# Both cross attentions over stacks of two sequences in one stream of heads, and semaphore clears by range

## The chip, the cores and the metric

One core of a Trainium2 chip runs the whole program. The metric is the device time of one execution in microseconds. Times and rows of the trace are in microseconds from the start of the span unless marked ns. TensorE is PE in the profile (PEld its weight loads), VectorE DVE, ScalarE ACT, GpSimd POOL, SyncE SP; SPq and the like are the engines' own instruction queues.

## What is computed

x is 8 sequences (B) of 256 tokens (L) by 128 features (P); ctx has the same shape. Four layers, each a cross attention and a feed-forward, are added to x in turn. Two of the attentions are ordinary softmax attentions of x over ctx with a bias on every projection. In layer 2 it has 8 heads of 16, inside a block whose self-attention is masked to the diagonal; in layer 3 it has 16 heads of 8 and a mask on the keys:

```python
qh = (x @ wq.T + bq).reshape(Bx, N, H, d).transpose(0, 2, 1, 3)
kh = (memory @ wk.T + bk).reshape(Bx, -1, H, d).transpose(0, 2, 1, 3)
vh = (memory @ wv.T + bv).reshape(Bx, -1, H, d).transpose(0, 2, 1, 3)
a = softmax(einsum('bhnd,bhmd->bhnm', qh, kh) / sqrt(d))
ca = einsum('bhnm,bhmd->bhnd', a, vh).transpose(0, 2, 1, 3).reshape(Bx, N, Cx)
ca = ca @ mha_out_w.T + mha_out_b
```

Layer 3 calls it as `x = x + L3_xattn(layernorm(x), ctx, ctx, mask)`, with `score = where(mask, score, -10000)` ahead of the softmax.

## The kernel before, in words

The program is written engine by engine: each stage is one or more `nc.Block()`s, with a program for every engine in it and a barrier at its end, and semaphores within. Nothing schedules: the order on each engine is the order in the code. The stages run one after the other (`LAYERS`): in layer 2 `stage_self_attention`, `stage_attention_8`, `stage_relu_ffn`; then all of that layer's semaphores are cleared in a block of GpSimd's (`Kit.retire_semaphores`, L100, one `sem_clear` each); then `stage_fourier`, `stage_attention_16` and the experts.

Both attentions are `stage_cross_attention` (L1672). Scores are made in one pass of bf16 matmuls: q and k are each split into three bf16 parts (high, middle, low), and the six products that matter are put into the rows of one contraction, a *stack*. For a head of D channels a stack has R = 6D rows of parts, in q's stack three rows for the negated row maxima (also split in three) against ones in k's, and three more for the mask in the 16-head stage. Maxima come from a first pass S = q'k (queries on the partitions, L1938), reduced by VectorE (L1877). Then the pass E (L1948), keys on the partitions, has the maxima in it as three rows, so that ScalarE's Exp (L1908) gives the probabilities straight away; they meet the values in L1924, which also sum the denominator.

A stage has three blocks.

1. `norm_and_transpose`: normalises (16 heads only) and transposes all 16 tiles, and loads ctxT.
2. The entry. For four sequences at a time, TensorE projects q, k and v into all eight banks (L1817 to L1821); VectorE adds biases (L1793 to L1800); ScalarE casts high and middle (L1769, L1772), VectorE subtracts (L1805, L1808). SP writes every part as often as a slot of the stack needs it, 24 transfers (L1742), and waits for all of them; then it loads the stacks of the first three sequences (`load`, L1713), of R+3 or R+6 rows, one sequence each. GpSimd clears the six stack buffers first (L1757) and `val` (L1761, L1762). The 16-head stage also makes three parts of the mask on 8 partitions (L1781 to L1786).
3. The stream. A *slot* works at three sequences: S of sequence s, E and values of s-1, output of s-2. In every slot the engines go through the heads h in step. S has two banks (`BS`), E two, the values two, the output and the transposed maxima one each. Once half of a sequence's maxima are there, VectorE splits them (L1850 to L1856), TensorE turns them (L1963), VectorE copies them out (L1860), and SP writes them to DRAM (L2006), waits, and reads them into the three rows (L2008). SP also reloads a stack when its buffer is free. In the 16-head stage it first loads four experts (L1137).

The waits that matter in TensorE's slot are these:

```python
pe.wait_ge(stacked[s % RING], (i + s // RING) * 32 + 32)
have(pe, mx_r, b * H + h + 1 - len(BS))
pe.wait_ge(nrow[h // HB][e % RING], (i + e // RING) * 16 + 16)
have(pe, ex_r, b * H + h + 1 - len(BE))
```

## Time and profile before

| | us |
|---|---|
| median of 3 runs (1464.49 to 1465.40) | 1464.67 |
| profiled execution | 1464.97 |
| its span | 1462.7 |
| 8-head stage, entry (its first two blocks) | 38.0 |
| 8-head stage, stream | 89.2 |
| 16-head stage, entry | 75.9 |
| 16-head stage, stream | 162.3 |
| last work of layer 2 to first of the next | 4.6 |

Busy over the span: PE 1104.7 us (76%), DVE 1052.6 (72%), ACT 632.9 (43%), POOL 638.0 (44%). A busy share is a mean over stages with different limits, so the table above cuts the span into stages; what holds a stage is read from the wait that ends last in it. A name such as L_qs stands for both stages' tiles (L2_qs and L3_qs), the buffer numbers being left out.

### The profile page before, as it was taken

What the parts mean: (1) busy time and instruction counts of PE and PEld (TensorE: products, weight loads), DVE (VectorE), ACT (ScalarE), POOL (GpSimd) and SP (SyncE); (2) the same over time, 40 slices, a digit from 0 to 9 for tenths busy, and PEclk for the clock granted to TensorE, in tenths of its full rate; (3) what the DMA queues carried; (4) which work ended last, traced back from release to release, by engine and by line L of the source; (5) the groups of instructions that cost most, each with busy time, mean ns of one, the idle gap of its engine ahead of it and who ended that gap; (6) DMA issues with size and microseconds to landing.
All of it is one profiled execution on the core that took longest, in us unless ns stands there. A gap on an engine that the chain in (4) does not pass through costs nothing. (4 is left out here: it accounts for less than half of the span.)

```text
span 1462.7 us, 21512 instructions
## 1 busy us (share of the span) xinstructions
PE 1104.7 (76%) x6671; PEld 810.4 (55%) x6674; DVE 1052.6 (72%) x2674; ACT 632.9 (43%) x1486; POOL 638.0 (44%) x752
## 2 busy tenths in 40 slices
PE   3773589999998699999247847431788848799997
PEld 3551356777776577888234525320344436588886
DVE  3547737666667798999857853693677568999987
ACT  1335557666664343443034522111455625354543
POOL 1210127766678395666330026360000057566664
PEclk9886689999999699999768979565799968899999
DMA  4150000000000011111072200018221011101112
GB/s 141 57 204 0 30 1 1 1 2 1 2 1 1 1 47 47 51 44 51 1 232 89 70 1 1 29 60 217 73 53 54 3 58 51 36 30 51 33 33 65
DMA packets 63019, 70.31 MB, mean 48 GB/s; under 512 B 8330, under 2 KB 45203, under 8 KB 62044
## 3 DMA queue, kind: packets, MB, share of 16 engines
q1 hardware_dynamic: 62924, 69.14, 15.5%
q8 instruction: 48, 0.79, 0.2%
q14 instruction: 47, 0.39, 0.1%
HBM read 54.47 MB, written 15.43 MB: 48 GB/s over the span
## 5 line engine op out<-in xcount | busy, mean ns | idle before, releaser
L1228 POOL CAST e_h_high<-e_h 128x512 fp32r<-128x512 f32 x288 | 256.2, 920 | 155.2 <-ACT e_h L1403 152.5
L1294 DVE TENSOR_TENSOR e_h_low<-e_h,e_h_high 128x512 fp32r<-128x512 f32 x288 | 253.4, 937 | 20.8 <-POOL e_h_high L1228 12.5
L1908 ACT ACTIVATE L_prob<-bank 128x512 f32<-128x512 f32 x192 | 112.5, 602 | 127.6 <-PE bank L1948 126.3
L1403 ACT ACTIVATE e_h<-bank,w_L_b 128x512 f32<-128x512 f32 x160 | 108.7, 691 | 116.4 <-PE bank L1427 116.3
L1877 DVE TENSOR_REDUCE L_nmax<-bank 128x2 f32<-128x512 f32 x192 | 123.1, 684 | 26.7 <-PE bank L1938 25.6
L1012 ACT ACTIVATE ca_prob<-ca_sm,ca_mx 128x128 f32<-128x128 f32 (+1 forms) x256 | 113.6, 447 | 58.1 <-DVE ca_mx L940 58.0
L1938 PE MATMUL bank<-L_ks,L_qs 128*128 128x256 bf16 x384 | 81.4, 299 | 58.4 <-DMA L_ks<-L_stack 48.9
L884 POOL TENSOR_SCALAR ca_prob<-ca_prob,ca_rden 128x128 f32<-128x128 f32 x128 | 77.9, 609 | 105.3 <-DVE ca_rden L950 105.3
L1403 ACT ACTIVATE e_h<-bank 128x512 f32<-128x512 f32 x128 | 76.2, 600 | 101.6 <-PE bank L1427 94.2
L885 POOL TENSOR_SCALAR ca_prob<-ca_prob,ca_rden 128x256 f32<-128x256 f32 x128 | 118.7, 928 | 0.0
L1425 PE MATMUL bank<-e_x_high,e_first_high 128*128 128x512 f32 x288 | 115.0, 399 | 1.9 <-ACT e_h L1403 1.9
L1426 PE MATMUL bank<-e_x_low,e_first_high 128*128 128x512 f32 x288 | 114.5, 398 | 0.0
L1427 PE MATMUL bank<-e_x_high,e_first_low 128*128 128x512 f32 x288 | 114.3, 397 | 0.0
L1438 PE MATMUL bank<-e_h_high,e_second_low 128*128 128x512 f32 x288 | 113.5, 394 | 0.2 <-POOL e_h_high L1228 0.2
L1439 PE MATMUL bank<-e_h_high,e_second_high 128*128 128x512 f32 x288 | 112.9, 392 | 0.0
L1990 POOL COPY L_val<-L_all_v 128x256 f32 (+1 forms) x16 | 6.6, 424 | 229.9 <-PE bank L1924 176.7
L936 DVE CUSTOM_DVE_ANT_0 ca_sm<-bank,ca_bar 128x128 f32<-128x128 f32 (+1 forms) x256 | 75.7, 352 | 29.3 <-PE bank L1080 29.3
L1442 PE MATMUL bank<-e_h_low,e_second_high 128*128 128x512 f32 x288 | 80.8, 400 | 13.0 <-DVE e_h_low L1294 13.0
L1948 PE MATMUL bank<-L_qs,L_ks 128*128 128x256 bf16 x384 | 74.5, 281 | 9.9 <-DMA L_qs<-L_maxima 7.6
L1938 PEld LDWEIGHTS bank<-L_ks,L_qs 128*128 128x128 bf16 x384 | 31.3, 102 | 90.2 <-DMA L_ks<-L_stack 49.3
L946 DVE COPY ca_pT<-bank 128x768 f32<-128x768 f32 x64 | 61.2, 956 | 23.3 <-PE bank L1091 23.0
L1442 PEld LDWEIGHTS bank<-e_h_low,e_second_high 128*128 128x128 f32 x288 | 55.0, 191 | 28.1 <-DVE e_h_low L1294 17.0
(347 smaller groups left out, 2460.9 us busy)
## 6 DMA issues: line engine op xcount, KB each, us to landing
e_gate_row<-e_gate_rows SPq DMA_DIRECT2D x64, 256.0 KB, 3.1
L_stack<-L_parts SPq DMA_DIRECT2D x48, 256.0 KB, 3.6
e_raw<-in_L_W SPq DMA_DIRECT2D x20, 256.0 KB, 3.4
L_qs<-L_stack SPq DMA_DIRECT2D x8, 432.0 KB
L_ks<-L_stack SPq DMA_DIRECT2D x8, 432.0 KB
L_qs<-L_stack SPq DMA_DIRECT2D x8, 396.0 KB
L_ks<-L_stack SPq DMA_DIRECT2D x8, 396.0 KB
e_raw<-in_L_up_w SPq DMA_DIRECT2D x8, 256.0 KB, 6.2
```

Source lines behind the costliest of these rows:

```text
L885: ins = nc.gpsimd.tensor_scalar(prob[r][:, o, P:3 * P], prob[r][:, o, P:3 * P], rden[r][:, o, 1:2], None, ALU.mult)
L1012: ins = nc.scalar.activation(prob[r][:, o, a:b], sm[u % NSM][:, o, a:b], ACT.Exp, bias=mx[r][:, o, j:j + 1], scale=1.0, accum_out=den[r][: ...
L1228: nc.gpsimd.tensor_copy(h_high[n % 2][:, c, :], h[n % 2][:, c, :]).then_inc(high_r, 1)
L1294: nc.vector.tensor_tensor(h_low[n % 2][:, c, :], h[n % 2][:, c, :], as_f32(h_high[n % 2][:, c, :]), ALU.subtract).then_inc(low_r, 1)
L1403: nc.scalar.activation(h[n % 2][:, c, :], k.bank[UPS[(4 * n + c) % NU]][:], act_fn, bias=w["L3_b1"][:, u:u + 1] if bias else 0.0).then_inc ...
L1425: nc.tensor.matmul(hidden, high, x_high[kind][:, i % 2, :], start=True, stop=False)
L1426: nc.tensor.matmul(hidden, high, x_low[kind][:, i % 2, :], start=False, stop=False)
L1427: nc.tensor.matmul(hidden, low, x_high[kind][:, i % 2, :], start=False, stop=True).then_inc(up_ps, 1)
L1438: nc.tensor.matmul(out, low, h_high[n % 2][:, c, :], start=(c == 0), stop=False)
L1439: nc.tensor.matmul(out, high, h_high[n % 2][:, c, :], start=False, stop=False)
L1442: ins = nc.tensor.matmul(out, second_high[:, e, c * P:(c + 1) * P], h_low[n % 2][:, c, :], start=False, stop=(c == 3))
L1877: nc.vector.tensor_reduce(nmax[s % RING][:, 2 * h:2 * h + 2], k.bank[BS[h % 2]][:].rearrange("p (t l) -> p t l", t=2), AX.X, ALU.max, nega ...
```

## The change

Each attention becomes one block. A stack now holds two sequences (2L = 512 columns to a head), and the buffers, three pairs for 8 heads and two for 16, are allocated in the stage before, where ScalarE clears them by copying a zero:

```diff
+def stacks(k, tag, rows, width, ring, memory):
+    k.stack[tag] = tuple([k.sb(f"{tag}_{n}{j}", [P, 2 * width], BF16, memory) for j in range(ring)] for n in ("qs", "ks"))
+    k.cleared[tag] = k.sem(f"{tag}_cleared")
+    k.cleared_from[tag] = 96 if rows > 96 else 0
+def clear(k, act, tag, side, ring):
+    dst = k.stack[tag][side][ring][k.cleared_from[tag]:P, :].bitcast(F32)
+    k.nc.scalar.copy(dst, k.w["zero"][k.cleared_from[tag]:P, 0:1].to_broadcast(list(dst.shape))).then_inc(k.cleared[tag], 1)
...
+            @block.scalar
+            def _(act):
+                for at in range(6):
+                    clear(k, act, "L2", at % 2, at // 2)
```

The six above are in `stage_self_attention`. Two of the 16-head stage's four stand ahead of and behind ScalarE's loop in `stage_fourier`, the other two in slot 0 of the attention. The semaphores go by ranges:

```diff
-                for s in self.sems[since:]:
-                    pool.sem_clear(s)
+                numbers = sorted(s.num for s in self.sems[since:])
+                first = 0
+                for n in range(1, len(numbers) + 1):
+                    if n == len(numbers) or numbers[n] != numbers[n - 1] + 1:
+                        pool.sem_clear(range(numbers[first], numbers[n - 1] + 1))
+                        first = n
```

In the attention only sequences 0 and 1 are prepared ahead of the first score. `PREPARED` says in which slot, and at which heads, q and k of the others are projected and biased; `STACKED` ahead of which slot SP's program has a pair's transfers. A part is written to DRAM once for q and once for k, and the six slots of a stack are read from there by three transfers a side:

```diff
-    SLOTS = (0, 0, 0, 1, 1, 2), (0, 1, 2, 0, 1, 0)
-    RING = 3
-    BS, BE, BV, B_MAX, B_OUT = (2, 3), (5, 6), (7, 0), 1, 4
+    RUNS = (0, 0, 3), (3, 0, 2), (5, 0, 1)
+    RUNS = RUNS, tuple((slot, 3 - c, c) for slot, _, c in RUNS)
+    BS, BE, BV, B_OUT, B_MISC = (0, 1, 2), (3, 4), 5, 6, 7
+    FIRST_HALF, SECOND_HALF = (HB + 2, 3) if H > 8 else (HB + 1, 1)
+    if H > 8:
+        PREPARED = {0: {2: (1, 3), 3: (5, 7)}, 1: {4: (5, 8)}, 2: {5: (5, 8)}, 3: {6: (5, 8)}, 4: {7: (5, 8)}}
+        STACKED = {1: 1, 3: 2, 5: 3}
+    else:
+        PREPARED = {0: {2: (0, 1), 3: (2, 3)}, 1: {4: (2, 3), 5: (4, 6)}, 2: {6: (3, 6)}, 3: {7: (3, 6)}}
+        STACKED = {1: 1, 2: 2, 4: 3}
...
+                def to_stack(m):
+                    for n in range(3):
+                        for b in (2 * m, 2 * m + 1):
+                            low_is_here(sp, b) if n == 2 else sp.wait_ge(part_r[n], b + 1)
+                        for side in range(2):
+                            sp.dma_start(parts_in_dram[m, (n, 2 - n)[side], :, side], parts[m % 2][:, n, side, :, :].rearrange("p b t -> p (b t)")).then_inc(parts_out[n], 16)
+                    own_rows(m)
+                    for n in range(3):
+                        sp.wait_ge(parts_out[n], 32 * (m + 1))
+                    for side in range(2):
+                        rows_in(sp, m, side)
```

For sequences 2 to 7 GpSimd makes the two subtractions of the split (`split`), after a slot's copy of `val` and its share of the output bias; for 0 and 1 VectorE does. ScalarE has the casts at these places of its slot, and issues the maxima's transfers itself, from SBUF straight into the three rows:

```diff
+                def split(b):
+                    p, at = parts[b // 2 % 2], b % 2
+                    pool.wait_ge(part_r[0], b + 1)
+                    pool.wait_ge(qk_r, 2 * b + 2)
+                    nc.gpsimd.tensor_tensor(pair(rest[at]), pair(qk[at]), p[:, 0, :, b % 2, :], ALU.subtract).then_inc(rest_r, 1)
+                    pool.wait_ge(part_r[1], b + 1)
+                    nc.gpsimd.tensor_tensor(p[:, 2, :, b % 2, :], pair(rest[at]), p[:, 1, :, b % 2, :], ALU.subtract).then_inc(part_r[2], 1)
...
+                def maxima(b, half):
+                    m, c = b // 2, b % 2
+                    act.wait_ge(nt_r, b * 2 + half + 1)
+                    rows = qs[m % RING][R:R + 3, :].rearrange("r (h c t q) -> r h c t q", h=H, c=2, t=T2)
+                    for t in range(T2):
+                        act.dma_start(rows[:, half * HB:(half + 1) * HB, c, t, :], nT[half][c][t:6 * HB:T2, :]).then_inc(nrow[half][c], 16)
...
+                        if h == 0:
+                            for b in PREPARED.get(s - 1, {}) if s >= 2 else ():
+                                middle(b)
+                        if h == H - 1:
+                            for b in PREPARED.get(s, {}):
+                                high(b)
+                                if s == 0:
+                                    middle(b)
```

S has three banks, the values one; the projections of q and k and the turned maxima share bank 7, each waiting for the one before to be read. The all_v additions are at four heads of slot 0. The maxima are turned at heads `FIRST_HALF` and `SECOND_HALF`. An expert's weights are loaded behind stack 1 (two) and stack 2 (two). The slots are no longer in a loop.

How the rows move, at three places. The first is SP at the start of the 8-head stream, where L_stack is the DRAM stack, L_nT the turned maxima and L_maxima their copy in DRAM. Before:

```order
L1713 DMA L_qs<-L_stack 99x2048
L1713 DMA L_ks<-L_stack 99x2048
L1713 DMA L_qs<-L_stack 99x2048
L1713 DMA L_ks<-L_stack 99x2048
L1728 UNCONDITIONAL_BRANCH
L1996 UNCONDITIONAL_BRANCH [waits barrier_Pool_Activation_PE_DVE_SP_release]
L2006 DMA L_maxima<-L_nT_a 24x128 [waits L2_nT]
L2008 DMA L_qs<-L_maxima 3x1024 [waits L2_nwrote0]
L2006 DMA L_maxima<-L_nT_b 24x128 [waits L2_nT]
L2008 DMA L_qs<-L_maxima 3x1024 [waits L2_nwrote0]
```

Now, the end of the first pair (L_parts_of_pairs is the DRAM copy of the parts; two transfers of the high parts stand ahead):

```order
L1813 DMA L_parts_of_pairs<-L_parts 32x4x512 [waits L2_part1]
L1813 DMA L_parts_of_pairs<-L_parts 32x4x512
L1813 DMA L_parts_of_pairs<-L_parts 32x4x512 [waits L2_first_low]
L1813 DMA L_parts_of_pairs<-L_parts 32x4x512
L1804 DMA L_qs<-in_stack_fill 3x2x2048
L1789 DMA L_qs<-L_parts_of_pairs 48x2x2048 [waits L2_parts_out2,L2_parts_out1,L2_parts_out0]
L1789 DMA L_qs<-L_parts_of_pairs 32x2x2048
L1789 DMA L_qs<-L_parts_of_pairs 16x2x2048
L1789 DMA L_ks<-L_parts_of_pairs 48x2x2048
L1789 DMA L_ks<-L_parts_of_pairs 32x2x2048
L1789 DMA L_ks<-L_parts_of_pairs 16x2x2048
```

SP's chain of maxima is gone. The 24 transfers of parts that stood ahead of the rows before are six for each pair now, followed by the pair's own three rows and six transfers back.

The second is ScalarE from the last cast of the 8-head entry to its second slot. Before:

```order
L1772 ISA [waits L2_rest]
L1772 COPY L_parts<-L_rest 128x512
L1766 REGISTER_ALU
L1766 COMPARE_AND_BRANCH
L1728 UNCONDITIONAL_BRANCH
L2041 UNCONDITIONAL_BRANCH [waits barrier_Pool_Activation_PE_DVE_SP_release]
L1908 ACT_TABLE_LOAD
L1908 ACTIVATE L_prob<-bank 128x512 [waits L2_e_ps] x7
L1899 COPY L_out<-bank 128x256 [waits L2_pv_ps]
L1908 ACTIVATE L_prob<-bank 128x512 [waits L2_e_ps]
```

Now:

```order
L1998 COPY L_xT<-bank 128x512 [waits L2_xT_ps] x3
L2017 DMA L_qs<-L_nT_a 3x4x128 [waits L2_nT]
L2017 DMA L_qs<-L_nT_a 3x4x128
L2006 CAST L_parts<-L_qk 128x2x256 [waits L2_qk]
L2010 CAST L_parts<-L_rest 128x2x256 [waits L2_rest]
L2006 CAST L_parts<-L_qk 128x2x256 [waits L2_qk]
L2010 CAST L_parts<-L_rest 128x2x256 [waits L2_rest]
L2045 ACT_TABLE_LOAD
L2045 ACTIVATE L_prob<-bank 128x512 [waits L2_e_ps] x2
L2017 DMA L_qs<-L_nT_b 3x4x128 [waits L2_nT]
L2017 DMA L_qs<-L_nT_b 3x4x128
L2045 ACTIVATE L_prob<-bank 128x512 [waits L2_e_ps] x5
```

The table load and the first exponentials stand behind the casts of sequences 2 and 3 and the maxima's transfers; before they opened a block of their own.

The third is GpSimd at the clears. Before:

```order
L1572 UNCONDITIONAL_BRANCH
L97 UNCONDITIONAL_BRANCH [waits barrier_Pool_Activation_PE_DVE_SP_gather]
L100 ISA x53
L96 UNCONDITIONAL_BRANCH
L714 UNCONDITIONAL_BRANCH [waits barrier_Pool_Activation_PE_DVE_SP_gather]
```

Now:

```order
L1588 UNCONDITIONAL_BRANCH
L98 UNCONDITIONAL_BRANCH [waits barrier_Pool_Activation_PE_DVE_SP_gather]
L104 ISA
L97 UNCONDITIONAL_BRANCH
L722 UNCONDITIONAL_BRANCH [waits barrier_Pool_Activation_PE_DVE_SP_gather]
```

Fifty-three clears became one.

## Rows read from the trace of the kernel before

**Rows 1.** Windows by stage: window, its us, busy us (count) per engine, PEclk, DMA share, GB/s
```profile
730.10:768.10 38.00, 16.26 (x80) 14.36 (x80) 21.43 (x44) 13.43 (x21) 12.98 (x14) 0.68 0.73 226
768.10:857.30 89.20, 69.42 (x608) 40.09 (x608) 63.99 (x184) 43.12 (x88) 2.49 (x6) 0.92 0.18 64
941.00:1016.90 75.90, 17.60 (x80) 14.33 (x80) 50.92 (x100) 12.13 (x20) 29.93 (x18) 0.63 0.46 127
1016.90:1179.20 162.30, 126.77 (x1152) 69.97 (x1152) 104.56 (x248) 82.78 (x168) 2.60 (x6) 0.93 0.19 51
```

**Rows 2.** Timeline, 8-head stage up to the first score (start us, us)
```profile
731.31 0.59 ACT L812 COPY L_xnT<-bank 128x512 f32<-128x512 f32 x1 [21.55 <-PE bank L820]
735.45 1.22 PE L1817 MATMUL bank<-L_xnT,w_L_wq 128*128 128x256 f32 x2 [1.61 <-DMA L_ctxT<-in_ctxT]
762.90 0.34 SPq L1713 DMA_DIRECT2D L_qs<-L_stack  x1
768.15 1.04 PE L1938 MATMUL bank<-L_ks,L_qs 128*128 128x256 bf16 x4 [20.09 <-DMA L_ks<-L_stack]
```

**Rows 3.** Timeline, 16-head stage up to the first score
```profile
951.93 11.63 POOL L1757 MEMSET L_qs<- 128x4096 bf16 x3 [4.21 <-POOLq L778]
963.74 10.75 DVE L1786 TENSOR_SCALAR L_mpart<-L_mfloat 8x256 bf16<-8x256 f32 x3
980.76 20.75 SPq L1742 DMA_DIRECT2D L_stack<-L_parts  x24
1016.92 1.03 PE L1938 MATMUL bank<-L_ks,L_qs 128*128 128x256 bf16 x4 [28.85 <-DMA L_ks<-L_stack]
```

**Rows 4.** Groups by form in the entry of the 8-head stage (busy us, mean ns)
```profile
L1793 DVE TENSOR_SCALAR L_qk<-bank,w_L_bq 128x256 f32<-128x256 f32 x8 | 3.8, 480 | 1.3 <-PE bank L1818 1.2
L1805 DVE TENSOR_TENSOR L_rest<-L_qk,L_parts 128x512 f32<-128x512 f32 x8 | 5.0, 685 | 0.0
L1769 ACT CAST L_parts<-L_qk 128x512 f32 x8 | 4.9, 618 | 8.8 <-DVE L_qk L1797 8.8
```

**Rows 5.** DMA view, 762.8 to 770 us in 40 slices
```profile
GB/s 0 0 0 0 0 114 114 23 23 46 91 205 273 273 250 273 273 296 364 296 250 250 273 296 387 273 273 250 273 250 432 341 296 250 250 273 296 387 273 273
```

**Rows 6.** Windows: slot 0 and a steady slot of 8 heads, a steady slot of 16
```profile
768.10:776.40 8.30, 5.58 (x20) 1.54 (x20) 6.74 (x18) 0.00 (x0) 0.00 (x0) 0.50 0.43 174
831.50:840.98 9.48, 7.76 (x77) 4.83 (x76) 7.85 (x23) 5.38 (x11) 0.35 (x1) 1.00 0.01 3
1080.09:1097.88 17.79, 14.78 (x146) 8.71 (x146) 12.93 (x31) 10.38 (x21) 0.43 (x1) 1.00 0.22 55
```

**Rows 7.** Waits in three steady slots of the 16-head stage (us, times, longest)
```profile
DVE L_nmax L1877 <- PE bank L1938: 4.8, 6, 0.8
PE bank L1924 <- ACT L_prob L1908: 3.3, 3, 1.1
```

**Rows 8.** Groups: POOL's tensor_tensor (860 to 916 us), and the page's costliest of DVE
```profile
L1584 POOL TENSOR_TENSOR rf_t<-rf_y,w_L_vecs 128x512 f32<-128x512 f32 x4 | 4.9, 1267 | 0.1
L1294 DVE TENSOR_TENSOR e_h_low<-e_h,e_h_high 128x512 fp32r<-128x512 f32 x288 | 253.4, 937 | 20.8 <-POOL e_h_high L1228 12.5
```

**Rows 9.** Around the semaphore clears (window), start of the 16-head stage's norm (timeline)
```profile
916.20:920.80 4.60, 0.00 (x0) 0.00 (x0) 0.03 (x1) 0.00 (x0) 0.00 (x0) 0.50 0.00 0
941.12 1.64 DVE L272 BATCH_NORM_STATS2 nt_six<-x_stream 128x6 f32<-128x128 f32 x8 [0.33 <-PEq L713]
```

**Rows 10.** Timeline: table load; SP's transfers of score maxima, 16-head stage
```profile
765.99 1.28 ACT L1908 ACT_TABLE_LOAD   x1 [10.18 <-PEq L1728]
1025.22 0.34 SPq L2006 DMA_DIRECT2D L_maxima<-L_nT_a  x1
1034.05 0.25 SPq L2008 DMA_DIRECT2D L_qs<-L_maxima  x1
1079.84 0.31 SPq L2006 DMA_DIRECT2D L_maxima<-L_nT_a  x1
1081.45 0.24 SPq L2008 DMA_DIRECT2D L_qs<-L_maxima  x1
```

More of the change, by code:

```diff
@@ L706, in stage_fourier @@
     TURNS = B // S
+    k.raw["e3"], k.raw_in["e3"] = [k.sb(f"e3_raw{j}", [P, 2, 512], F32, k.rest) for j in range(4)], k.sem("e3_raw")
+    stacks(k, "L3", 54, 16 * L, 2, k.attention3)
     with ExitStack() as local:
@@ new lines, in stage_cross_attention @@
+        xT, ctxT = sb("xT", [P, NT, P])[0], sb("ctxT", [P, B, L])[0]
+        xn = sb("xn", [P, NT, P])[0] if norm else stream
+        six, two, rstd = (sb(n, s)[0] for n, s in (("six", [P, NT, 6]), ("two", [P, NT, 2]), ("rstd", [P, NT])))
+        qk, rest, parts = sb("qk", [P, 2 * L], c=2), sb("rest", [P, 2 * L], c=2), sb("parts", [P, 3, 2, 2, L], BF16, 2)
+        if masked:
+            mrow, mfloat, mpart = sb("mrow", [B // 2, 2 * L], U8)[0], sb("mfloat", [B // 2, 2 * L])[0], sb("mpart", [B // 2, 3, 2 * L], BF16)[0]
@@ new lines, in _ @@
+                if norm:
+                    order = Order(k, pool, "pool")
+                    for j, t in enumerate(groups_of):
+                        pool.wait_ge(stats, n0 + j + 1)
+                        rstd_on_pool(k, order, two[:, t, 1], rstd[:, t], t.stop - t.start).then_inc(rs, 1)
+                    order.close()
+                for j, x in enumerate(val):
+                    nc.gpsimd.memset(x[:, :, :, 0:1], 1.0)
+                    nc.gpsimd.memset(x[:, :, :, 1:32], 0.0).then_inc(val_r, 1)
@@ L2036, in _, with normalised @@
[L2036 to L2038 removed]
+                def normalised(tiles):
+                    for t in tiles:
+                        if t in (0, T):
+                            v.wait_ge(rs, n0 + t // T + 1)
+                        ins = ts(xn[:, t, :], stream[:, t, :], two[:, t, 0:1], rstd[:, t:t + 1], ALU.subtract, ALU.mult)
+                        if t % T == T - 1:
+                            ins.then_inc(xn_r, 1)
@@ new lines, in first_rests, with first_lows @@
+                def first_rests(b):
+                    v.wait_ge(part_r[0], b + 1)
+                    order.mark(tt(pair(rest[b]), pair(qk[b]), parts[0][:, 0, :, b, :], ALU.subtract))
+                    order.settle()
+                    v.sem_inc(first_rest, 1)
+                def first_lows(b):
+                    v.wait_ge(part_r[1], b + 1)
+                    tt(parts[0][:, 2, :, b, :], pair(rest[b]), parts[0][:, 1, :, b, :], ALU.subtract).then_inc(first_low, 1)
+                for c in range(2):
+                    nc.vector.memset(nparts[c][:], 0.0)
@@ new lines, in _ @@
+                if norm:
+                    for t in groups_of:
+                        ln_stats(k, order, stream[:, t, :], six[:, t, :], two[:, t, :], lambda ins: ins.then_inc(stats, 1))
+                    normalised(range(0, T))
+                if masked:
+                    mask_parts()
+                for b in range(2):
+                    queries(b)
+                    keys(b)
+                for b in range(2):
+                    first_rests(b)
+                for b in range(2):
+                    first_lows(b)
@@ new lines, in turn_maxima, with values @@
+                def turn_maxima(b, half):
+                    pe.wait_ge(np_r, b * 2 + half + 1)
+                    misc_free("max", b, half)
+                    nc.tensor.transpose(k.bank[B_MISC][:].bitcast(BF16)[0:2 * NB * HB, 0:P], flat(nparts[b % 2][:]), w["ident_bf"][:]).then_inc(nt_ps, 1)
+                def values(b, g):
+                    pe.wait_ge(ex_r, b * H + 4 * g + 4)
+                    if b * G + g >= 1:
+                        pe.wait_ge(o_ev, b * G + g)
+                    for t in range(T2):
+                        for h in range(4 * g, 4 * g + 4):
+                            r = 32 * (h % 4)
+                            ins = mm(k.bank[BV][r:r + 32, 0:L], val[b % 2][:, t, h, :], prob[h % NP][:, t, :], start=(t == 0), stop=(t == T2 - 1), tile_position=(0, r))
+                    ins.then_inc(pv_ps, 1)
```

640 lines of the change are left out of this document (326 added, 314 removed).

## Prediction

> **What bounds the kernel now.** I first cut the span into stages with the windows view [rows 1]. The 8-head cross attention has an entry of 38.0 us (730.1 to 768.1) in which no score is computed, and a stream of 89.2 us. The 16-head one has an entry of 75.9 us (941.0 to 1016.9) and a stream of 162.3 us. The change lives in these 365 us.
>
> Next I read the timeline of each entry for what ends last. Both end on the same wait: the first score matmul at 768.15 and 1016.92 waits for the stack to come back from DRAM, TensorE having idled 20.1 and 28.9 us [rows 2, 3]. Ahead of that lies a serial line: the parts of all 8 sequences are made, written in 24 transfers whose issue alone spans 20.8 us, awaited together, and only then loaded. In the 16-head stage the line starts late as well: three 8x256 operations of VectorE took 10.75 us (3.6 each) while GpSimd ran its memsets of 3.9 us each [rows 3].
>
> Then the streams, by the window over one steady slot [rows 6]. The 8-head slot lasts 9.48 us with TensorE busy 7.76, VectorE 7.85, ScalarE 5.38; the 16-head slot 17.79 with 14.78, 12.93, 10.38. No engine is full: the slot is TensorE's program in order, with pauses for the others. The waits view over three 16-head slots shows two kinds [rows 7]: VectorE's maxima wait for scores (4.8 us, 1.6 a slot; two banks of scores are too few), and the last group of values in a slot waits for the last exponential (3.3 us, 1.1 a slot).
>
> **The change part by part.** The sum is made against the profiled execution, 1464.97 us beside a span of 1462.7; it stands 0.3 us above the median of 1464.67, so the two need no correction.
>
> *Entry of the 8 heads.* Only two sequences go ahead of the first score. Four transposes and one evacuation are done 1.8 us after the start (the evacuation at 731.31 took 0.59). All of ctxT landed within 5.3 us before [rows 2]; a quarter of the bytes should need about 3.3. The four projections then end at 5.9, and VectorE has both sequences' q and k at 7.0 (four of 0.48). Splitting is a chain between ScalarE (0.62 a cast) and VectorE (0.69 a subtraction) [rows 4]: high, rest, middle, low for two sequences, interleaved, ends at 10.3. The last part lands in DRAM 2.3 us later. A stack is now 96 rows of 8 KB on two sides, 1.57 MB. The old loads of 4 KB packets ran at about 280 GB/s once going [rows 5], which makes 5.6 us; with issue and latency (the old first 0.79 MB took 5.2 us in all, 762.90 to 768.15 [rows 2]) I take 7.7. First score at 20.4 instead of 38.0: **-17.6 us** (bounds -14 and -21).
>
> *Entry of the 16 heads.* GpSimd's six memsets are gone, the clears being ScalarE's in earlier blocks. Statistics of 4 and 12 tiles (8 took 1.64 us [rows 9], and their aggregates come to it), the normalisation of 4 tiles and five short mask operations bring VectorE to 9.7; the same chain then ends at 14.7, the parts land at 17.0, the stack at 24.8, and the stage begins 0.3 us later than its norm did. **-50.8 us** (bounds -42 and -56).
>
> *Stream of the 8 heads.* What left the entry is now inside. Slot 0 carries for VectorE 8 maxima, four additions for all_v and the q and k of sequences 2 and 3: I get 11.2 us against 8.3 before [rows 6]. Behind its last maxima, ScalarE's program has high and middle of sequences 2 and 3, and each middle waits for a GpSimd subtraction of 1.27 us [rows 8]. That chain runs to about 15.2, low of sequence 3 to 16.6, its write to 19.2, its stack to 27; before, slots 0 and 1 took 8.3 and 9.5, so 17.8. So slot 2 starts **9 us** later than it did. The first exponential also stands behind this chain, and behind the table load of 1.28 us that used to be covered [rows 10]; it comes at 16.5, which the wait for the stack hides. Slots 2 and 3 carry more preparation: 0.9 us each for TensorE and VectorE, plus ScalarE held for rests that GpSimd has not made, plus the misc bank that lets TensorE run ahead by one head only. I take 5 for these. The third score bank gives nothing here: TensorE's 7.76 busy, the gaps of issue between its groups and the wait of 1.1 at the slot's end already make up the 9.48. **+14 us** (bounds +3, if preparation is covered, and +22).
>
> *Stream of the 16 heads.* Slot 0 saves 1 us: the first E had to wait before, since the maxima's transfer lay behind the expert loads (written 1025.22, fetched only at 1034.05) [rows 10]; now ScalarE issues it, and the experts go behind stack 1. In the seven other slots the third bank takes the 1.6 us of [rows 7], in four of them preparation gives about 0.9 back, and ScalarE's hold some more: -4. Stacks 2 and 3 are written at the start of slots 3 and 5 and take some 13 us of 16, so they land in time. **-5 us** (bounds -18, all waits but the last going away, and +12).
>
> *Clears and the rest.* The 53 single semaphore clears become one. The window between the last work of the layer and the first of the next is 4.6 us, while a plain change of block costs 0.33 [rows 9]: **-3.8 us** (bounds -2 and -4). ScalarE's clears of 4096 words, at 0.62 per 512 at most 4.9 us each, sit in a block where ScalarE idled (21.6 us up to the row at 731.31; the six short ones, 14.9 at most) [rows 2] and around the Fourier stage. The last one starts behind that stage's last evacuation, beside four residual additions: between 0 and 4.9, and I take **+0.5 us**.
>
> Sum: -17.6 -50.8 +14 -5 -3.8 +0.5 = -62.7, or **1402 us**. If every part took its own bound the ends would be 1366 and 1440.
>
> *One rule against one row.* The row: 3.6 us for an 8x256 operation beside a GpSimd memset of 3.9, and 937 ns for VectorE's subtraction beside GpSimd casts where the same form takes 685 alone [rows 3, 4, 8]. So GpSimd's work can hold VectorE's. The Trainium skill, SBUF — State Buffer, section "Who interferes with whom", makes this an exclusive lock held for a whole instruction, against VectorE operations in two-port modes or with two SBUF inputs, and never against tensor_reduce; by that rule the maxima stay free but the splitting of maxima does not.
>
> **The rivals.**
> *A, the stream pays (1378).* The third bank removes more than one wait a slot and preparation fits the idle time (VectorE 12.93 of 17.79 [rows 6]): 8-head stream +3 and 16-head stream -18. For it: all engines have room. Against: TensorE's order is what fills the slot. -17.6 -50.8 +3 -18 -3.3 = -86.7.
> *B, GpSimd holds VectorE (1414).* GpSimd gets 12 subtractions of 1.27 us and 16 shorter operations in each stage; in each slot VectorE has two runs of four dependent 0.17 us operations (splitting maxima), of which several have two SBUF inputs. If half of the 28 operations in each stage stop such a run for half of 1.27, that is 9 us a stage, of which I let 12 in all reach the end. For it: the 3.6 us above; against: VectorE has slack. The rule of the skill named above points here.
> *C, stacks come late everywhere (1424).* If every second slot waits 3 to 4 us for its stack (6 refills), 22 us come back; and TensorE's clock falls with such idling: the granted clock was 0.92 over the stream, 0.50 (its level of 1.2 GHz) in slot 0 behind the idle entry, and 1.00 in the steady slots [rows 1, 6].
> *D, slower than before (1503).* The maxima no longer go by DRAM, but in 256-byte pieces straight into three rows, on the same transfer engines as stacks of 1.57 MB. A pair of such small transfers took 1.4 us each in a quiet slot and 8.8 for the first one behind expert loads [rows 10]. If one per sequence took 8.8, less 2.5 us of slack, in all 16 sequences, that is +101: 1503. It turns the sign from 3.9 us of wait a sequence. Against: only six stack loads of some 6 us and four expert loads run inside the streams.
>
> **How the numbers follow.** 0.49 for the forecast, 0.25 for A, 0.14 for B, 0.09 for C, 0.03 for D. The likeliest is 1402. The range runs from a little below A to a little above C, 1374 to 1426, leaving out D and the tails of the bounds. Chances: a measurement of this kernel tells about 0.2% (3 us) from no change. Faster takes all of A, B, C and the forecast save 0.01 for same: 0.96, 0.01, 0.03.
>
> **What would show it.** Right: first score about 20 us after the 8-head stage begins and 25 after the 16-head one; slot 2 of the 8 heads about 27 us after slot 0, TensorE waiting there on a stack; 16-head slots of 16.5 to 17.5; no row for scores waiting in VectorE; the gap around the clears about 1 us. Wrong: an entry above 25 or 33 us (the load's rate), 8-head slots under 9.3 or 16-head slots under 16 (A), runs of 0.17 us operations stretched beside GpSimd (B), TensorE waiting for a stack at more than two slots (C), or E waiting for maxima by more than 2 us a slot (D).

## The result

| | us |
|---|---|
| before, median of 4 runs on the same chip (1461.45 to 1465.40) | 1464.58 |
| changed, median of 4 runs (1476.01 to 1484.61) | 1484.18 |
| ratio, 95% interval | 1.0129 (1.0108 to 1.0150) |
| forecast, range | 1402.0 (1374 to 1426) |

The changed kernel is 1.3% slower; the forecast was 62.7 us faster, with a chance of 0.03 for slower. The profiled execution of the changed kernel took 1484.25 us, its span 1482.5, so 19.8 more than the span before. The windows view cuts it as [rows 1] did: entry and stream of the 8 heads, entry and stream of the 16 (window, its us, busy us and count of PE, PEld, DVE, ACT, POOL, then PEclk, DMA share, GB/s):

```profile
731.20:756.20 25.00, 7.20 (x24) 5.43 (x24) 4.43 (x10) 4.52 (x8) 1.06 (x4) 0.57 0.59 140
756.20:881.20 125.00, 84.91 (x664) 51.61 (x664) 72.35 (x201) 51.86 (x101) 22.29 (x28) 0.87 0.26 59
961.20:1000.90 39.70, 8.06 (x24) 5.38 (x24) 16.59 (x65) 11.82 (x10) 5.55 (x8) 0.53 0.51 93
1000.90:1199.30 198.40, 137.48 (x1208) 83.56 (x1208) 112.60 (x264) 88.17 (x180) 22.39 (x28) 0.87 0.32 50
```

Both entries are shorter than before (38.0 to 25.0, 75.9 to 39.7), both streams longer by 36 us (89.2 to 125.0, 162.3 to 198.4). TensorE's busy time grew by 15 and 11 us in the streams, with 56 matmuls more in each (projections and transposes that left the entry) and at a granted clock of 0.87 where it was 0.92 and 0.93; the rest is waiting. What it waits for, the timeline says: loads of the stacks as SyncE issues them, and the matmuls that waited for them (in square brackets the idle time and what ended it), first of the 8 heads, then of the 16:

```profile
744.14 1.92 SPq L1789 DMA_DIRECT2D L_qs<-L_parts_of_pairs  x3
746.10 1.87 SPq L1789 DMA_DIRECT2D L_ks<-L_parts_of_pairs  x3
756.21 0.61 PE L2160 MATMUL bank<-L_ks,L_qs 128*128 128x256 bf16 x2 [17.09 <-DMA L_ks<-L_parts_of_pairs]
789.68 0.56 PE L2160 MATMUL bank<-L_ks,L_qs 128*128 128x256 bf16 x2 [3.49 <-DMA L_ks<-L_parts_of_pairs]
809.19 0.61 PE L2176 MATMUL bank<-L_qs,L_ks 128*128 128x256 bf16 x2 [4.18 <-DMA L_qs<-L_nT_a]
...
979.55 2.29 SPq L1789 DMA_DIRECT2D L_qs<-L_parts_of_pairs  x3
981.88 2.10 SPq L1789 DMA_DIRECT2D L_ks<-L_parts_of_pairs  x3
1000.92 1.04 PE L2160 MATMUL bank<-L_ks,L_qs 128*128 128x256 bf16 x4 [20.49 <-DMA L_ks<-L_parts_of_pairs]
1025.28 2.17 SPq L1789 DMA_DIRECT2D L_qs<-L_parts_of_pairs  x3
1047.46 0.61 PE L2160 MATMUL bank<-L_ks,L_qs 128*128 128x256 bf16 x2 [10.97 <-DMA L_ks<-L_parts_of_pairs]
1095.54 0.61 PE L2160 MATMUL bank<-L_ks,L_qs 128*128 128x256 bf16 x2 [12.19 <-DMA L_ks<-L_parts_of_pairs]
1143.20 0.60 PE L2160 MATMUL bank<-L_ks,L_qs 128*128 128x256 bf16 x2 [12.44 <-DMA L_ks<-L_parts_of_pairs]
```

The forecast gave a load of 1.57 MB 7.7 us with issue and latency. From the first issue to the first score it took 12.1 us with 8 heads (744.14 to 756.21) and 21.4 with 16 (979.55 to 1000.92), although both have the same bytes in the same packets of 4 KB. The DMA view of that second load (979.5 to 1001 us, 40 slices: busy share of the 16 transfer engines in tenths, GB/s):

```profile
DMA  2026879989899799569687875979353545332120
GB/s 46 19 30 158 181 122 168 183 61 61 76 76 99 61 84 76 53 76 145 91 99 91 91 84 99 114 69 61 23 46 53 69 69 91 61 53 46 38 61 30
```

The engines are 70% busy or more for half of that time and, after a start of 120 to 180 GB/s, move mostly 60 to 100; before the change they moved about 280 [rows 5]. So they hold packets that don't get through. The rest of the account is small: the gap around the semaphore clears went from 4.6 to 1.2 us, and a slot that waits for no transfer and prepares no sequence lasts 10.20 us with 8 heads and 16.30 with 16 (9.48 and 17.79 before [rows 6]):

```profile
846.80:857.00 10.20, 7.88 (x81) 4.84 (x77) 7.70 (x23) 5.47 (x11) 1.10 (x2) 1.00 0.01 1
1111.50:1127.80 16.30, 14.42 (x146) 8.67 (x145) 12.90 (x31) 11.18 (x23) 3.37 (x4) 1.00 0.52 93
```

### The profile page after: what moved, and what is told of

The parts are those of the page before. It is cut to its first block and busy times, and to the rows that moved or that the text cites. A ratio compares the mean times of both kernels' runs of the same rounds, so it can differ in the third digit from the quotient of the medians.

```text
span 1482.5 us, 20537 instructions
## 1 busy us (share of the span) xinstructions
PE 1113.1 (75%) x6671; PEld 819.0 (55%) x6674; DVE 1015.8 (69%) x2638; ACT 655.8 (44%) x1496; POOL 640.9 (43%) x776
## 5 line engine op out<-in xcount | busy, mean ns | idle before, releaser
L1304 DVE TENSOR_TENSOR e_h_low<-e_h,e_h_high 128x512 fp32r<-128x512 f32 x288 | 253.6, 937 | 22.1 <-POOL e_h_high L1238 14.4
L1967 DVE TENSOR_REDUCE L_nmax<-bank 128x2 f32<-128x512 f32 x192 | 125.0, 681 | 101.7 <-PE bank L2160 100.9
L2176 PE MATMUL bank<-L_qs,L_ks 128*128 128x256 bf16 x384 | 80.6, 298 | 28.6 <-ACT L_prob L2045 13.9
L2160 PEld LDWEIGHTS bank<-L_ks,L_qs 128*128 128x128 bf16 x384 | 37.9, 106 | 95.7 <-DMA L_ks<-L_parts_of_pairs 79.2
L2113 PE MATMUL bank<-L_prob,L_val 128*32 128x256 f32 x768 | 52.3, 391 | 17.5 <-ACT L_prob L2045 17.5
```

The lines of the kernel that those rows point to most:

```text
L1304: nc.vector.tensor_tensor(h_low[n % 2][:, c, :], h[n % 2][:, c, :], as_f32(h_high[n % 2][:, c, :]), ALU.subtract).then_inc(low_r, 1)
L1967: nc.vector.tensor_reduce(nmax[s % 2][:, 2 * h:2 * h + 2], k.bank[BS[(s * H + h) % 3]][:].rearrange("p (t l) -> p t l", t=2), AX.X, ALU.ma ...
L2160: ins = mm(k.bank[BS[u % 3]][:, j * L:(j + 1) * L], q[:, at + j * P:at + (j + 1) * P], kk[:, at:at + L], start=True, stop=True)
```

## The experiments

In the tables "8" and "16" are the whole stages in us, from the stage's first work to the first of the next stage, and "load" is the first load of the 16-head stage, from its first issue to the first score. Before the change the stages took 127.4 and 238.2.

### Are the loads what was lost, and what makes them slow?

Four kernels on one chip (before: 1464.19). **no_refills** leaves out the loads of the parts of pairs 1 to 3 in both stages, so that their scores come out of cleared rows (for which the 8-head buffers are cleared whole).

```diff
-                    for side in range(2):
-                        rows_in(sp, m, side)
+                    if m == 0:
+                        for side in range(2):
+                            rows_in(sp, m, side)
```

> Leaves out the loads of the parts for the stacks of pairs 1 to 3 of both stages (their scores come out of cleared rows; the first pair's load stays). Theory L (the slow loads are what the stream lost): the three waits of 10.97, 12.19 and 12.44 us and one of 3.49 us go, and the two waits of 4.2 us for the turned maxima at pair boundaries of the 8-head stage go with them, 44 to 50 us in all: 1434 to 1440 us. Rival M (the streams are slow by their own chain of parts and maxima, and the loads only end last): the waits come back as waits for the parts or the maxima, and the time stays above 1465 us.

**whole_rows** and **padded** change where the parts lie in DRAM. With that the packets change too: in both, a row with 16 heads arrives in one packet of 16 KB where the change has four of 4 KB (238 and 235 packets in the first load, where the change has 525), so the 4 KB pieces that the expectation names for padded were not there.

```diff
-    parts_in_dram = nc.dram_tensor(..., [B // 2, 3, P // 4, 2, 4, 2 * L], BF16).ap()
+    parts_in_dram = nc.dram_tensor(..., [B // 2, 2, 3, P, 2 * L], BF16).ap()                     # whole_rows
+    parts_in_dram = nc.dram_tensor(..., [B // 2, 3, D, 2 * (H // 4) + 1, 4, 2 * L], BF16).ap()   # padded
```

> Changes only where the parts lie in DRAM: each side's rows whole and contiguous (16 KB a row with 16 heads, 8 KB with 8), not in 4 KB pieces that alternate between the sides. Theory S (the source's addresses set the rate: 90 GB/s where a row begins every 32 KB, 180 where every 16 KB): the rate doubles, the first load of the 16-head stage lands in 9 to 12 us instead of 21.4, its refills' waits of 11 to 12.4 us fall under 3, about 1440 us. Theory D (the destination: several pieces in a row to one partition, 4 with 16 heads, 2 with 8) : nothing changes, 21 us, 1480 to 1488 us.

> Rows of the parts in DRAM begin every 36 KB (16 heads) and 20 KB (8 heads) instead of 32 and 16, pieces of 4 KB within a row still one after another into one partition, and the two sides no longer alternate. Theory S (pitch of the source): first load of the 16-head stage in 9 to 13 us, about 1440 to 1450 us. Theory D (destination): 21 us as in the change, 1480 to 1488 us.

**one_load** writes a part once for each of its slots and loads a side in one transfer:

```diff
+    SLOTS = (0, 1, 2, 0, 1, 0), (2, 1, 0, 1, 0, 0)
...
-            for slot, first, count in RUNS[side]:
-                dst = (qs, ks)[side][r][slot * D:(slot + count) * D, :]...
+            dst = (qs, ks)[side][r][0:R, :].rearrange("r (g c) -> r g c", g=H // 4)
+            src = parts_in_dram[m, side].rearrange("n (d g) h c -> (n d) g (h c)", d=D)
```

> Writes each part once for every slot that it has (12 writes a pair instead of 6) and loads each side of a stack by one transfer over 96 or 48 partitions instead of three over 48, 32, 16 or 24, 16, 8. Theory F (few partitions, so few engines and destinations, in one transfer): the first load of the 16-head stage falls from 21.4 to 10 to 13 us, that of the 8-head stage from 12 to 7; with 6 more writes of 2 us of latency in parallel the time is about 1445 to 1455 us. Theory D or S: the rates stay at 90 and 180 GB/s and the time is 1484 or some us more, for the added writes.

| kernel | median us | ratio to before (95%) | 8 | 16 | load |
|---|---|---|---|---|---|
| the change | 1484.18 | 1.0129 (1.0108 to 1.0150) | 149.9 | 238.2 | 21.4 |
| no_refills | 1429.82 | 0.9757 (0.9740 to 0.9773) | 136.0 | 197.6 | 20.8 |
| whole_rows | 1481.15 | 1.0112 (1.0095 to 1.0128) | 149.3 | 234.6 | 20.5 |
| padded | 1481.74 | 1.0115 (1.0098 to 1.0132) | 151.3 | 234.5 | 19.3 |
| one_load | 1448.25 | 0.9895 (0.9869 to 0.9921) | 145.0 | 207.9 | 13.4 |

Without the three refills of each stage 54 us go, 13.9 with 8 heads and 40.6 with 16: more than the waits that name a stack (35.6 in the 16-head stage, 3.5 in the 8-head one), because the two waits of 4.2 and 4.35 us for turned maxima at pair boundaries go too (the longest for maxima is 1.5 us in no_refills). The waits make 47.6 us; the other 6.8 were not taken apart, and with them the time lies 4 us below the range of theory L. Theory L holds, rival M doesn't. In the change such a wait looks like this, ScalarE issuing the maxima while the stack's transfers, issued at 799.67 and 801.58, are under way; the matmul that needs the maxima starts only at 809.19, after 4.18 us:

```profile
799.67 1.86 SPq L1789 DMA_DIRECT2D L_qs<-L_parts_of_pairs  x3
801.58 2.33 SPq L1789 DMA_DIRECT2D L_ks<-L_parts_of_pairs  x3
...
801.42 0.73 ACTq L2017 DMA_DIRECT2D L_qs<-L_nT_a  x1
802.19 0.73 ACTq L2017 DMA_DIRECT2D L_qs<-L_nT_a  x1
```

The place in DRAM and the size of the packets are not the cause: whole_rows and padded lie within 3 us of the change (theory S falls). One wide transfer a side is much faster, although it adds six writes: the first load falls to 13.4 us, and the kernel is now faster than before. The ends of two first loads, of one_load and of spread, which comes next:

```profile
973.30 0.32 SPq L1789 DMA_DIRECT2D L_qs<-L_parts_of_pairs  x1
986.67 1.03 PE L2162 MATMUL bank<-L_ks,L_qs 128*128 128x256 bf16 x4 [14.25 <-DMA L_ks<-L_parts_of_pairs]
```

```profile
976.38 0.59 SPq L1790 DMA_DIRECT2D L_qs<-L_parts_of_pairs  x1
985.98 1.04 PE L2163 MATMUL bank<-L_ks,L_qs 128*128 128x256 bf16 x4 [10.46 <-DMA L_ks<-L_parts_of_pairs]
```

### The place of the rows on the partitions

A transfer over more rows also reaches farther over the partitions. Two kernels part these: **spread** (one_load) and **narrow_spread** (the change with its three narrow transfers) put the 48 rows of a 16-head stack on every second partition, 0 to 94, and the six added rows on 96 to 101. The matmuls read all 128 partitions anyway, and the others are cleared. With 8 heads (96 rows) nothing changes.

```diff
+    RB, EVERY = 96, 96 // R
...
-                dst = (qs, ks)[side][r][slot * D:(slot + count) * D, :]...
+                dst = (qs, ks)[side][r][slot * D * EVERY:(slot + count) * D * EVERY:EVERY, :]...
```

> one_load with the 48 rows of a 16-head stack on every second partition from 0 to 94 (the added rows on 96 to 101), the same bytes, packets, source and number of transfers. Theory W (what limits the load is how far its destinations lie apart over the partitions): the 16-head load falls from 10.5 us to about 7, entry and three refills gain 3 to 3.5 us each, 1435 to 1438 us. Theory E (the transfer engines or the source limit it): 10.5 us and 1446 to 1450 us as one_load.

> The change as it is, three narrow transfers a side with 4 KB pieces, but the rows of a 16-head stack on every second partition from 0 to 94. Theory W (what counts is how far apart the destinations of one transfer lie): the first load of the 16-head stage falls from 21.4 to 13 to 17 us and the refills' waits of 11 to 12.4 us to 4 to 8, 1455 to 1470 us. Theory N (what counts is the number of rows, so of pieces side by side, in one transfer: 24, 16 and 8): 20 to 21 us and 1480 to 1485 us.

**one_load_4k** takes the change's alternation of the sides in DRAM, and with it its packets of 4 KB, back into one_load:

> one_load with the two sides alternating in DRAM, so that rows come in pieces of 4 KB as in the change. If the wide transfer alone was the gain: first load of the 16-head stage in 10 to 11 us, 1448 us. If the longer contiguous rows had a part in it: 13 to 16 us, 1455 to 1465 us.

| kernel | median us | ratio to before (95%) | 8 | 16 | load |
|---|---|---|---|---|---|
| spread | 1435.63 | 0.9806 (0.9790 to 0.9823) | 146.1 | 194.3 | 9.6 |
| narrow_spread | 1442.93 | 0.9859 (0.9843 to 0.9876) | 150.5 | 196.8 | 11.7 |
| one_load_4k | 1467.69 | 1.0026 (1.0014 to 1.0038) | 152.7 | 218.4 | 14.0 |

narrow_spread is the sharpest result of the study. The same transfers, bytes, packets and source as in the change, at other partitions: 41 us less, the load 11.7 us instead of 21.4, more than theory W expected, and a kernel 1.4% faster than before. Its timeline, and its DMA view (979.5 to 1001 us, as for the change above):

```profile
979.48 2.29 SPq L1790 DMA_DIRECT2D L_qs<-L_parts_of_pairs  x3
981.81 2.10 SPq L1790 DMA_DIRECT2D L_ks<-L_parts_of_pairs  x3
991.21 1.04 PE L2161 MATMUL bank<-L_ks,L_qs 128*128 128x256 bf16 x4 [10.85 <-DMA L_ks<-L_parts_of_pairs]
```

```profile
DMA  0117798795897755543112000000000000000010
GB/s 0 46 40 124 225 267 213 191 206 130 267 259 206 183 175 206 122 122 91 53 46 46 30 0 0 0 0 0 0 0 0 0 0 0 0 0 0 0 30 0
```

Theory N (the number of rows in a transfer) falls. The spread also moved the added rows of maxima, ones and mask (from 48 to 96), which was not tried alone. But the first load, ahead of any maxima, already shows the effect, and slot_step_1 below has the added rows at 96, the 48 rows side by side, and the slowest load of all. one_load_4k came out beyond its upper case: with wide transfers the alternating layout costs 19.4 us, little of it in the first load (13.4 to 14.0). The entry up to the issue of that load took 21.9 us in place of 20.1 (the issues of its twelve writes span 7.66 us in place of 5.84), and the remaining loss, over eight writes and loads, was not taken apart. In the narrow transfers of the change the same layout cost 3 us at most (whole_rows).

What of the place counts: that rows are far apart, or which ones they are? Three kernels (one run each, before: 1461.61) load every slot of 8 rows by itself, twelve transfers a stack, with steps of 1, 4 and 8 partitions:

```diff
+    FIRST = (0, 8, 16, 24, 32, 40)    # step 1
+    FIRST = (0, 1, 2, 3, 32, 33)      # step 4
+    FIRST = (0, 1, 2, 3, 4, 5)        # step 8
...
+                dst = (qs, ks)[side][r][FIRST[slot]:FIRST[slot] + (count * D - 1) * EVERY + 1:EVERY, :]...
```

> The change with twelve transfers for a 16-head stack, one for each slot and side (8 rows, 4 pieces of 4 KB a row), rows side by side on the partitions as in the change. Twelve issues take 6 to 8 us. Both theories: as slow as the change or slower, first load 21 to 30 us, time 1484 to 1520 us.

> As slot_step_1, but the 8 rows of a slot on every fourth partition (slots beginning at 0, 1, 2, 3, 32 and 33). Both theories: much faster than slot_step_1, first load 10 to 14 us.

> As slot_step_4, but on every eighth partition (slots beginning at 0 to 5). Theory distance (the farther apart the rows of a transfer, the faster): 10 to 14 us, no slower than slot_step_4. Theory groups (rows 32 partitions apart, and rows of one block of four, go through the same port, as the port table of the Trainium skill's page SBUF — State Buffer has it; a transfer then reaches 4 ports here, 8 in slot_step_4, 2 in slot_step_1): slower than slot_step_4, 15 to 20 us, and faster than slot_step_1.

| kernel | us (one run) | 16 | load |
|---|---|---|---|
| slot_step_1 | 1488.99 | 242.7 | 26.2 |
| slot_step_4 | 1444.17 | 197.8 | 12.9 |
| slot_step_8 | 1458.21 | 214.0 | 16.4 |

The first scores of the three, in this order:

```profile
1005.69 1.04 PE L2164 MATMUL bank<-L_ks,L_qs 128*128 128x256 bf16 x4 [25.31 <-DMA L_ks<-L_parts_of_pairs]
```

```profile
992.18 1.03 PE L2164 MATMUL bank<-L_ks,L_qs 128*128 128x256 bf16 x4 [12.03 <-DMA L_ks<-L_parts_of_pairs]
```

```profile
993.85 1.03 PE L2164 MATMUL bank<-L_ks,L_qs 128*128 128x256 bf16 x4 [15.53 <-DMA L_ks<-L_parts_of_pairs]
```

Step 8 is farther apart than step 4 and slower, by 3.5 us a load and 14 us in all: theory distance falls, and theory groups forecast all three loads. These runs agree with the Trainium skill, SBUF — State Buffer, section "Door 1: The DMA port swizzle (why [64,N] ≈ [32,N])": four neighbouring partitions, and those 32 above them, share one of 16 ports. By its table a transfer reaches 2, 8 and 4 ports in the three kernels. An estimate from its 27.2 GB/s a port gives 1.57 MB 28.9, 7.2 and 14.4 us; measured 26.2, 12.9 and 16.4, the second bound from below by its twelve issues (8.4 us). The first lies below its estimate, so transfers behind one another overlap to some degree. The trace shows how the time goes with the partitions, and not the ports themselves. By the same table the change's transfers of 24, 16 and 8 rows reach 6, 4 and 2 ports, those of narrow_spread 8, 8 and 4, one_load 8 and spread 16; with 8 heads the narrow transfers (48, 32, 16 rows) reach 8, 8 and 4, the wide one 16. The measured loads fall in that order within each kind: 21.4, 11.7 (16 heads, narrow), 13.4, 9.6 (wide); 12.1, 8.6 (8 heads, narrow and wide).

Between the kinds the account is not complete. The same estimate, with the transfers one after another, gives 14.5, 8.4, 7.2 and 3.6 us for the loads with 16 heads, so 3 to 7 us stand on top, and narrow_spread (8, 8 and 4 ports) beats one_load (8), with the packets of 4 KB (one_load_4k, 14.0) as with those of 16. A rival for a part of the gain from narrow to wide is that small transfers keep fewer of the transfer engines at work: their mean busy share was 0.41 to 0.47 in the three loads by 8 rows, and 0.79 in that of one_load. It can't explain what separates those three, or narrow_spread from the change, as their transfers have the same rows and bytes.

### The clears, the stages one by one, and a better version

**clears_only** is the kernel before with the range clear alone (5 rounds, before: 1464.54):

> The kernel before with nothing but the range clear of the second layer's semaphores. By the two traces the gap goes from 4.6 to 1.2 us: 3.4 us less than before, 1460.8 us. Rival: something else in that gap (the barrier, VectorE's own start) takes the place, and the time is within 1 us of before.

1460.18 us, ratio 0.9968 (0.9954 to 0.9983): 4.4 us less by the medians, and the interval (2.5 to 6.7) holds the 3.4.

**mix** has the 8-head stage of before and the 16-head stage of one_load:

> The 8-head stage as it was before the change, the 16-head stage as in one_load. In one_load the 8-head stage took 145 us against 127.4 before. If the stages add up: 17 us less than one_load's 1448.3, 1431 us. Rival: stages disturb one another (memory held, the clock after the stage, a later start) and the time stays above 1438.

1436.00 us, ratio 0.9802 (0.9787 to 0.9817): 12.3 us less than one_load, not 17, so it lies between the two expectations. Its profiled run, 4.9 us above the median, has both stages longer: the 16-head one 211.5 us against 207.9 in one_load, the old 8-head one 131.4 against 127.4. Whether the stages disturb one another stays open. But the gain shows that the 8-head stage loses by the change even with wide loads.

**spread_early** moves the second pair's casts ahead of the turned maxima of slot 0 and puts an exponential of one column at the stage's start:

```diff
+                        if s == 0:
+                            for b, (_, k_at) in PREPARED[0].items():
+                                if h == k_at + 1:
+                                    high(b)
+                                    middle(b)
                         if s < B and h == min(FIRST_HALF + 2, H - 1):
                             maxima(s, 0)
```

> spread, with the second pair's first parts (high and middle of both sequences) in ScalarE's program right behind the head at which their keys are projected, not behind the turned maxima of slot 0, and with an exponential of one column at the stage's start. Theory C (these four casts with their two waits for GpSimd, and the load of the table of 1.28 us, hold up the first exponential: in the trace 768.33 to 775.13 without refills): the first exponential comes 5 to 6 us after the first E's start less, and the 8-head stage is 4 to 6 us shorter, the 16-head stage 3 to 6: 1426 to 1429 us. Rival P (slots 1 and 2 are slow by TensorE's level of 1.2 GHz and by their projections): under 2 us, 1433 to 1436 us.

1439.43 us, ratio 0.9825 (0.9805 to 0.9846), so nothing gained on spread. Theory C is right for the 8-head stage (146.1 to 141.0 us) and wrong for the 16-head stage (194.3 to 200.7). The timeline shows one wait that spread has not:

```profile
1004.41 1.50 ACTq L2020 DMA_DIRECT2D L_qs<-L_nT_b  x2
...
1005.04 0.49 SPq L1790 DMA_DIRECT2D L_qs<-L_parts_of_pairs  x1
1005.57 0.59 SPq L1790 DMA_DIRECT2D L_ks<-L_parts_of_pairs  x1
1006.21 2.76 SPq L1147 DMA_DIRECT2D e_raw<-in_L_W  x4
...
1015.76 0.61 PE L2183 MATMUL bank<-L_qs,L_ks 128*128 128x256 bf16 x2 [8.06 <-DMA L_qs<-L_nT_b]
```

With the parts ready earlier, the stack is issued at 1005.04 and four expert loads at 1006.21, beside the 12 KB of maxima at 1004.41, and E waits 8.06 us for these. In spread the stack was issued at 1010.92, 3.3 us behind the maxima (1007.66). So what was freed on ScalarE most likely came back as a collision of transfers; a kernel with the stack held back was not tried.

**spread_halves** loads each side in two transfers by columns, with a wait of its own ahead of the second half of the heads:

```diff
-                    for side in range(2):
-                        rows_in(sp, m, side)
+                    for half in range(2):
+                        for side in range(2):
+                            rows_in(sp, m, side, half)
...
+                            if h == HB and s % 2 == 0:
+                                second_half_landed(pe, s // 2)
```

> spread, with each side's load in two transfers by columns (first half of the heads, second half), and a wait of its own before the second half's scores. The first score then waits for half of the bytes: of loads of 8.5 us (8 heads) and 9.6 us (16 heads) 3 to 4 us less each, and the refills' last waits (0.8 us and 1 to 4 us) go: 1435.6 less 8 to 12, 1424 to 1428 us. Rival (the pieces of 4 and 8 KB instead of 8 and 16, and twice as many issues, take it back, or another wait ends last): 1433 us or more.

**all_of_16** puts it together, with the old 8-head stage:

> The 8-head stage as before the change, the 16-head stage with the wide loads, the spread rows, the early casts and the halves. mix gave 1436.0; the spread took 12.6 us off one_load, all of it in the 16-head stage by place; early casts 3 to 6 and halves 4 to 6 more: 1412 to 1418 us if they add up. Rival: the gains overlap, since a slot waits for one thing at a time: 1420 to 1425 us.

| kernel | median us | ratio to before (95%) | 8 | 16 |
|---|---|---|---|---|
| spread_halves | 1423.11 | 0.9718 (0.9701 to 0.9734) | 140.8 | 189.3 |
| all_of_16 | 1416.20 | 0.9673 (0.9656 to 0.9689) | old | 189.9 |

In spread_halves the first score of the 16-head stage comes 6.2 us after the first issue (970.46 to 976.70) instead of 9.6, and the time is a little below its range. all_of_16 is 3.3% faster than the kernel before and 4.6% faster than the change; its time is in the range, though the early casts add nothing to its 16-head stage (189.9 against 189.3), as above.

## Why the prediction was wrong

By its own terms, in us:

| term | forecast | measured |
|---|---|---|
| 8-head entry | -17.6 | -13.0 |
| 16-head entry | -50.8 | -36.2 |
| 8-head stream | +14 | +35.8 |
| 16-head stream | -5 | +36.1 |
| clears | -3.8 | -3.4 |
| ScalarE's clears, stage starts | +0.5 | +0.5 (what is left over) |
| sum | -62.7 | +19.8 |

- **The step that failed** is "The old loads of 4 KB packets ran at about 280 GB/s once going [rows 5], which makes 5.6 us", and with it the 7.7 us that both entries and the refills were given. It carried a rate over from one shape of destination (99 rows in one transfer) to another (48, 32, 16 or 24, 16, 8). The runs put 12.1 and 21.4 us in place of 7.7, and the partitions alone take the 21.4 to 11.7 (narrow_spread; slot_step_1, _4 and _8 show the same dependence). This one size sits in both entries (4.4 and 13.7 us of the 4.6 and 14.6 missed), and in six refills: no_refills gives 54.4 us back. The forecast with these two is 1402.0 + 18.1 + 54.4 = 1474.5; most of the other 9.7 us is the 8-head stream's own. The prediction's sign for it, a 16-head entry above 33 us, came: 39.7.
- **8-head entry, apart from the load**: the stack was to be issued after 12.7 us (20.4 less 7.7) and was issued after 12.9 (731.2 to 744.14). 16 heads: 17.1 and 18.4 (961.2 to 979.55). The chain of casts, subtractions and writes was priced well.
- **8-head stream**: without refills the stage takes 136.0, so 8.6 more than before. With the measured entry of -13.0 the stream costs +21.6 by itself, against the +14 of the forecast. Three sizes are short: slot 2 started 33.5 us after slot 0 (756.21 to 789.68, where 27 was forecast, 3.49 us of it on the stack) and 30.2 after it in no_refills; slot 2 itself then took 14.9 us in both kernels, 9.6 before, where all that slots 2 and 3 were given was 5 in sum; and steady slots last 10.20 us where 9.48 was to stay. ScalarE's casts ahead of the first exponential, with the table load, are worth some 5 of it (spread_early, 146.1 to 141.0).
- **16-head stream**: the mechanism that was to gain is there. In no_refills, slots 2 to 4, which prepare a sequence, last 17.0 us and the two behind them 16.34, where 17.8 was before and 16.5 to 17.5 forecast, and the stream comes to 158.4 us, so -3.9 against the forecast's -5. One part of it went the other way: slot 0 was to save 1 us and took 14.7 in place of 11.9. In the change this small gain was buried under three waits of 11 to 12.4 us, and slots 2 and 4 took 18.8. "So they land in time" is the sentence that fell with the rate.
- **Clears**: as forecast within 0.4, and alone 4.4 us by the medians.
- **Rival C** was the true one in kind: it gave six refills 3 to 4 us each. Three took 11 to 12.4, one 3.5, and two turned into waits for maxima of 4.2 and 4.35, in all 47.6 us where C had 22. Its clock came too: 0.87 over the streams, from 0.92 and 0.93. Its price left out the entries, where the slow load cost 18.1 more.
- **Rival D** was priced as a wait in every sequence. The collision exists (4.18 and 4.35 us, and 8.06 in spread_early), but only where a stack's load is in flight.
- **Rival A** did not come: no 8-head slot was under 9.3 us behind slot 0.
- **The bounds** were added up wrongly: every part at its own bound gives 1369 and 1446, not 1366 and 1440. The range doesn't rest on it.
- **Rival B** happened, but rarely. On the mean, the short operations that split the maxima took 167 to 231 ns in the 8-head stream, 168 to 172 before:

```profile
L1918 DVE CAST L_nparts<-L_nrest 128x8 bf16<-128x8 f32 x16 | 3.7, 231 | 0.5
L1914 DVE CAST L_nparts<-L_nmax 128x8 bf16<-128x8 f32 x16 | 3.1, 194 | 0.3
L1920 DVE TENSOR_TENSOR L_nparts<-L_nrest,L_nparts 128x8 bf16<-128x8 f32 x16 | 2.7, 167 | 0.5
L1916 DVE TENSOR_TENSOR L_nrest<-L_nmax,L_nparts 128x8 f32<-128x8 f32 x16 | 2.7, 167 | 0.5
```

A mean hides what happened. Here is one operation of each stream, each beside GpSimd's subtraction:

```profile
768.60 1.15 POOL L1847 TENSOR_TENSOR L_rest<-L_qk,L_parts 128x512 f32<-128x512 f32 x1 [7.22 <-ACT L_parts L2006]
768.64 1.14 DVE L1918 CAST L_nparts<-L_nrest 128x8 bf16<-128x8 f32 x1
1017.95 1.16 POOL L1849 TENSOR_TENSOR L_parts<-L_rest,L_parts 128x512 bf16<-128x512 f32 x1 [0.73 <-ACT L_parts L2010]
1018.03 1.10 DVE L1920 TENSOR_TENSOR L_nparts<-L_nrest,L_nparts 128x16 bf16<-128x16 f32 x1
```

Operations of 0.17 us took 1.14 and 1.10, and ended with GpSimd's. Of the 128 short operations in both streams, four started while one of GpSimd's additions or subtractions ran and were held so, 2.3 us in all; those that had started first were not. The rows agree with the lock that the forecast took from the Trainium skill, SBUF — State Buffer, section "Who interferes with whom". The 20 maxima that ran beside a subtraction took 682 ns, the others 681. What the forecast had wrong is how often they meet: half of 28 in each stage, where it was four in both.

What stays open: why one_load_4k loses 19 us where its first load is only 0.6 us longer, why the loads take 3 to 7 us more than the count of ports gives, how much of the gain from narrow to wide is the ports', and what makes the 8-head slot 0.7 us longer (one bank less for values and the extra casts are candidates; neither was tried alone).

## What to carry to other kernels

A rate read from a profile belongs to a shape of transfer, its destination partitions included; before carrying it over, ask what each single transfer covers, as transfers behind one another overlapped only in part here. Where the rows of a tile may lie anywhere, choose the step so that each transfer reaches many groups of four partitions, rows 32 apart not counted twice: for 48 rows every second partition turned a 1.3% loss into a 1.4% gain, while for 8 rows a step of 8 was slower than one of 4. A mean over a group of short operations can hide a single one that was held, so look at single rows before ruling a rival out. And when a chain is made earlier, look for what its transfer will now be issued beside.

## What the runs showed of the hardware

- 1.57 MB into 48 partitions, from first issue to first score, took 21.4 us side by side in transfers of 24, 16 and 8 rows, 11.7 us at every second partition, 13.4 in one transfer a side, 9.6 with both.
- Eight rows a transfer: 26.2 us at a step of 1, 12.9 at 4, 16.4 at 8.
- A full transfer engine is no measure of bytes: shares of 0.7 to 1.0 went mostly with 60 to 100 GB/s in the change and with about 200 in narrow_spread.
- Where 6 or 12 KB of maxima were issued beside a stack's load, the matmul that needs them waited 4.2 to 8.1 us, though another engine had issued them; without the refills the longest such wait was 1.5 us.
- A short VectorE operation that started while GpSimd subtracted lasted until GpSimd's end, 1.14 and 1.10 us in place of 0.17; tensor_reduce did not (682 ns beside a subtraction, 681 without).
